# Summing the squared relations in TensorE's accumulators instead of on GpSimd, with a new order of layers 0 and 1

**Trace summary.** One profiled execution on the slowest core, in us unless ns is written; L12 is line 12 of the kernel. 1 busy time (PEld: TensorE's weight loads), 2 busy tenths in 40 slices (PEclk: granted clock), 3 DMA queues, 4 the chain that ended last, 5 costly groups with the idle time before them and its releaser, 6 DMA issues.

```text
span 280.2 us, 4765 instructions; the slowest of 8 cores (274.4 to 280.2 us)
## 1 busy us (share of the span) xinstructions
PE 265.2 (95%) x1626; PEld 215.2 (77%) x1626; DVE 211.2 (75%) x514; ACT 165.7 (59%) x355; POOL 100.5 (36%) x131
## 2 busy tenths in 40 slices
PE   7999899999999999999999999989879999999980
PEld 7888778978888888878888878768567787777770
DVE  0576698888869379781656849989939988999685
ACT  1695678476366342652224533368939999998610
POOL 1015957541310092000000001006533799666642
PEclk9999999999999999999999999998979999999997
DMA  7999300000000000000000000077730833810022
GB/s 187 292 325 319 116 2 2 0 2 0 0 2 1 0 2 0 0 0 2 0 0 0 2 0 1 2 167 183 177 77 18 207 80 77 193 35 1 2 77 75
DMA packets 7800, 18.41 MB, mean 66 GB/s; under 512 B 1504, under 2 KB 1760, under 8 KB 7520
## 3 DMA queue, kind: packets, MB, share of 16 engines
q1 hardware_dynamic: 7776, 18.10, 23.6%
HBM read 8.66 MB, written 1.05 MB: 35 GB/s over the span
## 4 chain that ended last, share of the span: by engine, by line
PE 73%; DVE 13%; SPq 3%; issue 3%; POOL 3%; DMA 2%; ACT 1%; POOLq 0%; DVEq 0%
PE ps L1507 13%; PE ps L1509 13%; PE ps L1508 13%; PE ps L1530 9%; PE ps L1771 9%; PE ps L1788 5%; PE ps L1759 4%; SPq L295 3%; DVE xn L1010 2%; PE ps L1552 2%; DMA adjT<-ra 2%; DVE fa L997 1%; PE ps L1706 1%; PE ps L1558 1%; POOL fa L332 1%
## 5 line engine op out<-in xcount | busy, mean ns | idle before, releaser
L396 POOL TENSOR_SCALAR sc<-sc,rsum 128x512 f32<-128x512 f32 x64 | 43.3, 695 | 25.7 <-DVE rsum L1133 25.7
L633 ACT ACTIVATE sc<-sc,nmax 128x512 f32<-128x512 f32 x64 | 45.8, 720 | 1.4 <-DVE nmax L1127 1.4
L344 POOL TENSOR_TENSOR rstd<-veps,mhalf 128x2 f32<-128x2 f32 x14 | 10.3, 737 | 91.3 <-DVE veps L1092 81.6
L1127 DVE CUSTOM_DVE_ANT_0 sc<-ps,mask 128x512 f32<-128x512 f32 x64 | 41.6, 680 | 0.6 <-issue 0.6
L1771 PE MATMUL ps<-ident,sc 128*128 128x128 f32 x256 | 34.5, 277 | 0.0
L1771 PEld LDWEIGHTS ps<-ident,sc 128*128 128x128 f32 x256 | 29.6, 142 | 5.8 <-issue 1.6
L1530 PE MATMUL ps<-adjT,ra 128*128 128x512 f32 x128 | 31.6, 398 | 0.3 <-DVE ra L1041 0.3
L1530 PEld LDWEIGHTS ps<-adjT,ra 128*128 128x128 f32 x128 | 23.7, 188 | 6.4 <-DVE ra L1041 0.8
L982 DVE TENSOR_TENSOR ra<-ps,ra 128x512 fp32r<-128x512 f32 x20 | 13.4, 688 | 19.4 <-ACT ra L549 19.4
L549 ACT CAST ra<-ps 128x512 fp32r<-128x512 f32 x20 | 11.4, 584 | 22.4 <-PE ps L1530 20.4
L1139 DVE COPY fa<-ps 128x512 f32<-128x512 f32 x24 | 16.5, 686 | 5.8 <-PE ps L1771 5.6
(11 more groups left out here) (199 smaller groups left out, 691.3 us busy)
## 6 DMA issues: line engine op xcount, KB each, us to landing
ra<-ra SPq DMA_DIRECT2D x32, 128.0 KB, 2.4
adjT<-ra SPq DMA_DIRECT2D x32, 128.0 KB, 2.4
sc<-in_w_T SPq DMA_DIRECT2D x3, 512.0 KB, 16.8
fa<-in_x_T SPq DMA_DIRECT2D x2, 512.0 KB, 8.6
adj_n<-in_adj SPq DMA_DIRECT2D x1, 1024.0 KB, 10.1
mask<-in_adj_T SPq DMA_DIRECT2D x1, 1024.0 KB, 13.8
fa<-in_x SPq DMA_DIRECT2D x2, 512.0 KB, 16.8
mask<-in_qkv SPq DMA_DIRECT2D x1, 768.0 KB, 4.1
```

Of the source, the lines that this page charges most:

```text
L396: pool.tensor_scalar(SC[:, s % RING], SC[:, s % RING], rsum[:, s:s + 1], 1.0, ALU.mult, ALU.mult).then_inc(nrm, 1)
L633: nc.scalar.activation(SC[:, s % RING], SC[:, s % RING], ACT.Exp, bias=nmax[:, s:s + 1], scale=-1.0, accum_out=esum[:, s:s + 1]).then_inc( ...
L1127: nc.vector.tensor_tensor_reduce(out=SC[:, s % RING], in0=ps[:, scores_of(g) + u], in1=mask[:, 2 * pair + u], scale=-1.0, scalar=3.0e38, o ...
```

**Timings so far.**

- time, median of 3 runs: 280.31 us (279.63 to 280.46)
- profiled execution: its own time / span of the slowest core: 282.08 us / 280.2 us
- spans of the eight cores: 274.4 to 280.2 us
- granted TensorE clock, slowest core: 0.982
- busy, share of the span: TensorE, VectorE, ScalarE, GpSimd: 95%, 75%, 59%, 36%
- TensorE busy from 0 to 20 us: 18.41 us
- TensorE busy from 20 to 30, 30 to 40, 40 to 50, 50 to 60 us: 9.53, 9.03, 9.68, 10.00 us
- TensorE busy from 60 to 100, 100 to 120, 120 to 174 us: 39.84, 20.00, 53.77 us
- GpSimd additions of squares: four in `squares`, two in `all_squares`: median 1314 ns and 1286 ns each

**Computes.**

```python
# layer 0
rel = adjacency.T * (q @ k.T)                       # 512 x 512
rel = rel / norm(rel, axis=2, keepdims=True)        # root of the sum of squares of each row
x = layernorm(x + rel @ v)
# layer 1
norm_adj = adj * deg_inv_sqrt[:, None] * deg_inv_sqrt[None, :]
x = layernorm(x + norm_adj @ (x @ weight) + bias)
# layer 2: three steps of a gated graph network; layer 3: masked attention with 8 heads
x = layernorm(x + gated_steps(x, adj))
x = layernorm(x + attention(x, adj))
```

**Modification.** GpSimd's functions `squares` and `all_squares` go. TensorE's `squares` waits for ScalarE's squares themselves and runs four accumulating matmuls per column, one for each row tile, where it ran one. The calls of layers 0 and 1 stand in another order on GpSimd, ScalarE, VectorE and TensorE; the lists of layer 2 behind its first step and of layer 3 are as before. The first hunks, of GpSimd's functions and its list, are shown, then parts of TensorE's.

```diff
-            def squares(b, c):
-                gp.wait_ge(sq_f[b], c + 1)
-                pool.tensor_tensor(REL[b][:, 2 * c], REL[b][:, 2 * c], REL[b][:, 2 * c + 1], ALU.add).then_inc(sq_s[b], 1)
-
-            def all_squares(b):
-                gp.wait_ge(sq_s[b], 2)
-                pool.tensor_tensor(REL[b][:, 0], REL[b][:, 0], REL[b][:, 2], ALU.add).then_inc(sq_s[b], 1)
-
...
             constants()
             degree_roots()
-            squares(0, 0)
-            squares(0, 1)
-            all_squares(0)
             w4_sum()
+            w3_sum()
             row_norms(0)
-            w3_sum()
             w3_less_w4()
             rstd_of(0, 0, 0)
             rstd_of(0, 0, 1)
             w1_low()
-            w5_sum()
-            squares(1, 0)
             plus_bias(0, 0)
             plus_bias(0, 1)
-            squares(1, 1)
-            all_squares(1)
+            w5_sum()
...
             def squares(b):
                 if b == 1:
                     pe.wait_ge(va_l[1], 1)
-                pe.wait_ge(sq_s[b], 3)
+                pe.wait_ge(sq_f[b], 2)
                 for s in range(NT):
-                    ins = mm(ps[:, 4 * b, s:s + 1], REL[b][:, 0, s * P:(s + 1) * P], ones1[:, :], start=True, stop=True)
+                    for t in range(NT):
+                        ins = mm(ps[:, 4 * b, s:s + 1], REL[b][:, t, s * P:(s + 1) * P], ones1[:, :],
+                                 start=t == 0, stop=t == NT - 1)
                 ins.then_inc(ssq_ps[b], 1)
...
             values_0(0, 0)
-            values_0(0, 1)
             gram(0, 0)
             gram(0, 1)
+            values_0(0, 1)
             gram(0, 2)
             gram(0, 3)
...
             o_of(0, 0)
             o_of(0, 1)
+            squares(0)
             o_of(0, 2)
-            squares(0)
-            gram(1, 0)
             o_of(0, 3)
             flag()
+            gram(1, 0)
             gram(1, 1)
             gram(1, 2)
             gram(1, 3)
             values_0(1, 0)
+            values_0(1, 1)
             lo_words = flag_value()
-            values_0(1, 1)
             t_of(0)
```

More of the change, by code:

```diff
@@ L431, in _ @@
             row_norms(1)
-            wq_scaled()
             rstd_of(0, 1, 0)
@@ L440, in _ @@
             direct_low("wv")
+            wq_scaled()
             direct_low("wo")
@@ L655, in _ @@
             row_sum(1)
[L656 to L659, removed]
             row_sum(2)
             row_sum(3)
+            xT_hi(1, 0)
+            values_hi(0, 0)
+            xT_hi(1, 1)
+            rel_hi(0, 0)
+            values_hi(0, 1)
             adjacency(0)
             adjacency(1)
-            rel_hi(0, 0)
             rel_hi(0, 1)
@@ L677, in _ @@
             x1s_hi(0, 0)
+            gate_weights("u3")
+            x1s_hi(0, 1)
             rel_hi(1, 0)
-            rel_hi(1, 1)
-            x1s_hi(0, 1)
             values_hi(1, 0)
             values_hi(1, 1)
-            rel_squares(1, 0)
+            rel_hi(1, 1)
             x1_norm(0, 0)
@@ L686, in _ @@
             t_hi(0, 0)
+            rel_squares(1, 0)
             t_hi(0, 1)
             rel_squares(1, 1)
-            gate_weights("u3")
-            gate_weights("w5")
             centred_squares(1, 0, 0)
@@ L693, in _ @@
             x2_hi(0, 0)
-            gate_weights("u5")
+            gate_weights("w5")
             x2_hi(0, 1)
@@ L697, in _ @@
             first_h(0, 1)
+            gate_weights("u5")
             a_hi(0, 0, 0)
@@ L706, in _ @@
             x1_norm(1, 0)
-            x1_norm(1, 1)
             t_hi(1, 0)
             t_hi(1, 1)
+            x1_norm(1, 1)
             centred_squares(1, 1, 0)
@@ L712, in _ @@
             x2_hi(1, 0)
+            z_tanh(0, 0, 0)
             x2_hi(1, 1)
@@ L716, in _ @@
             hv_tanh(0, 0, 0)
-            z_tanh(0, 0, 0)
             hv_tanh(0, 0, 1)
+            direct_hi("wk")
             z_tanh(0, 0, 1)
+            a_hi(1, 0, 0)
             h_hi(0, 0, 0)
-            a_hi(1, 0, 0)
             a_hi(1, 0, 1)
             h_hi(0, 0, 1)
+            direct_hi("wv")
             hn_hi(0, 0, 0)
             hn_hi(0, 0, 1)
+            direct_hi("wo")
             a_hi(0, 1, 0)
             a_hi(0, 1, 1)
[L728 to L731, removed]
             r_tanh(1, 0, 0)
@@ L735, in _ @@
             r_tanh(0, 1, 1)
+            direct_hi("wq")
             z_tanh(1, 0, 0)
@@ L1187, in _ @@
             y_lo(0, 1)
+            degrees()
             xT_lo(1, 0)
+            rel_of(0, 0)
             xT_lo(1, 1)
@@ L1191, in _ @@
             values_lo(0, 1)
[L1192 to L1195, removed]
             rel_of(0, 1)
             rel_lo(0, 0)
+            degree_roots()
             rel_lo(0, 1)
+            adjacency_low(0)
+            adjacency_low(1)
+            gate_weights("w4")
+            squares_copy(0)
             y_lo(1, 0)
             y_lo(1, 1)
-            squares_copy(0)
-            adjacency_low(1)
-            gate_weights("w4")
+            low_flag()
             mean_0(0, 0)
-            low_flag()
             mean_0(0, 1)
             squared_sums(0, 0, 0)
+            bias_columns()
             squared_sums(0, 0, 1)
@@ L1211, in _ @@
             rel_of(1, 0)
+            scaled_x1(0, 1)
             x1s_lo(0, 0)
+            x1s_lo(0, 1)
             rel_of(1, 1)
-            scaled_x1(0, 1)
+            values_lo(1, 0)
             rel_lo(1, 0)
-            x1s_lo(0, 1)
+            values_lo(1, 1)
             rel_lo(1, 1)
-            values_lo(1, 0)
-            values_lo(1, 1)
-            bias_columns()
             t_lo(0, 0)
             t_lo(0, 1)
-            gate_weights("wd")
-            gate_weights("u3")
             mean_1(0, 0)
@@ L1228, in _ @@
             squared_sums(1, 0, 1)
-            const_row()
             norm_1(0, 0)
             norm_1(0, 1)
+            gate_weights("wd")
+            gate_weights("u3")
             gate_weights("w5")
@@ L1234, in _ @@
             x2_lo(0, 1)
+            const_row()
+            h_lo(0, 0, 0)
+            h_lo(0, 0, 1)
             squares_copy(1)
             gate_weights("u5")
-            h_lo(0, 0, 0)
             mean_0(1, 0)
             mean_0(1, 1)
-            h_lo(0, 0, 1)
+            a_lo(0, 0, 0)
             squared_sums(0, 1, 0)
-            a_lo(0, 0, 0)
+            a_lo(0, 0, 1)
             squared_sums(0, 1, 1)
-            a_lo(0, 0, 1)
             scaled_x1(1, 0)
@@ L1249, in _ @@
             r_times_h(0, 0, 0)
+            r_times_h(0, 0, 1)
             t_lo(1, 0)
             t_lo(1, 1)
-            r_times_h(0, 0, 1)
             mean_1(1, 0)
@@ L1260, in _ @@
             x2_lo(1, 1)
+            z_times_h(0, 0, 0)
             h_lo(1, 0, 0)
             h_lo(1, 0, 1)
-            z_times_h(0, 0, 0)
             new_h(0, 0, 0)
+            h_lo(0, 1, 0)
+            a_lo(1, 0, 0)
+            a_lo(1, 0, 1)
             z_times_h(0, 0, 1)
             new_h(0, 0, 1)
-            h_lo(0, 1, 0)
             h_lo(0, 1, 1)
-            a_lo(1, 0, 0)
-            a_lo(1, 0, 1)
             hn_lo(0, 1, 0)
@@ L1854, in _ @@
             u5_of(0, 0, 0)
+            wd_of(0, 0, 0)
             u5_of(0, 0, 1)
-            wd_of(0, 0, 0)
             first_hT(1, 0)
@@ L1861, in _ @@
             u3_of(1, 0, 0)
+            u3_of(0, 1, 0)
             u3_of(1, 0, 1)
@@ L1864, in _ @@
             hn_of(0, 0, 1)
-            u3_of(0, 1, 0)
+            w4_of(1, 0, 0)
+            w4_of(1, 0, 1)
             u3_of(0, 1, 1)
             a_of(0, 1)
-            w4_of(1, 0, 0)
-            w4_of(1, 0, 1)
             w5_of(1, 0, 0)
-            w5_of(1, 0, 1)
             w4_of(0, 1, 0)
@@ L1875, in _ @@
             w5_of(0, 1, 1)
+            w5_of(1, 0, 1)
             wd_of(1, 0, 0)
```

**Outcome.** Change in run time: +4.1%.

The changed kernel takes 291.88 us (median of 4 runs, 291.49 to 292.72) beside 280.16 us of the kernel before: a ratio of 1.0408, 95% interval 1.0377 to 1.0440. That is 11.7 us, where 3.5 us were forecast.

What follows compares the result with a forecast made beforehand. TensorE, nearly always busy and running its queue in order, was taken as the bound. 280.3 + 5.1 for added matmuls - 2.0 for waits + 0.4 for a new wait gave 283.8 us, 8 times in 10 between 281.6 and 285.9 us.

Steps and rivals of the forecast that it cites:

- the net cost that was forecast: Whole kernel: added matmuls 5.1 us, less waits 2.0 us, plus a new wait 0.4 us; 3.5 us forecast.
- TensorE sets the pace: Where the change acts, TensorE is busy 38.2 of 40 us, then 113.6 of 114; added work moves everything behind it.
- The price of the added matmuls: Column sums of squares, both batches: three more sets of four matmuls cost 2.7 and 2.4 us, together 5.1 us.
- The waits that go: TensorE's waits for GpSimd's chain, the flag and two low parts vanish: 1.9 us, 2.0 us with small gaps.
- GpSimd's sum: Only the first batch's chain of GpSimd additions held TensorE up, by 0.5 us; that wait goes.
- two low parts: TensorE's waits for low parts of the tiles, 0.3 and 0.2 us, which the new order can take away.
- the wait for the flag: A TensorE wait of 0.9 us that the new order can take away.
- A new wait: Batch 0's gather, behind batch 1's relations: its chain starts later behind longer squares, adding 0.4 us.
- the sum's silence on the clock: One-column matmuls of the squares were priced by operand load, paid again per row tile: 5.1 us, without a clock term.

**Why the direction was right and the size was wrong.**

The main cause of the measured 11.7 us is the granted clock of TensorE: long runs of matmuls with one output column brought it from 1.00 to half on all eight cores, twice in a pass (in a second profile of the same kernel once on one core and twice on seven). With the same 32 matmuls made 128 columns wide and nothing else changed but the copy of the result, the clock stayed at 1.00 from 20 to 80 us on all cores, and the kernel was 1.41% slower than before and no longer 4.08%. About two thirds of the loss, some 7.5 of 11.7 us by the ratios (8.4 by the medians), are therefore the clock. The other third is near the net cost that was forecast.

Step by step:

- TensorE sets the pace, so that added work moves everything behind it. This held. In the changed kernel an ordinary core, one whose loads were not late, shows TensorE busy for all of 20 to 70 us.
- The price of the added matmuls, forecast as 5.1 us from the four-matmul sets of before. This held at full clock: sixteen matmuls took 3.50 us in either batch on an ordinary core, beside 0.9 and 0.8 us for four, so 5.3 us more.
- The waits that go, forecast as 2.0 us with the small gaps and put down for the most part to the new order. The waits for GpSimd's sum, for the flag and for two low parts are all gone on an ordinary core, but not by the order alone. With only one row tile summed in the new order, the wait for the flag was back with 0.7 to 1.5 us, and TensorE waited 1.2 us ahead of the gather; the longer squares fill what were waits. With GpSimd's additions put back into the new order, TensorE waited 3.9 us for them and the kernel took 290.54 us.
- A new wait, put at 0.4 us because the relations of batch 1 now lie ahead of the gather of batch 0. They lay there in the kernel before as well, and no such wait shows on an ordinary core; the wait that did come, 1.6 us ahead of the first squares, came on one late core.
- The net of these, forecast as 3.5 us, is close to what the wide matmuls show: 285.0 beside 281.72 us, 3.3 us. Part of that agreement is chance: on the middle of the eight cores layers 0 to 2 took 2.3 us longer than before and layer 3, where no cost was forecast, 1.9 us.
- The step that failed is the sum's silence on the clock. It took the price of a matmul with one output column from rows in which the clock was 1.00 and put only its slot into the sum ("it is the operand load that is paid"). In those rows the run of such matmuls was 0.9 us long. A run of 3.5 us had a second price, on the work behind it: on an ordinary core the products next in line were spaced 0.21 us where 0.12 us is normal. Such a core spent 6.8 us at half clock, about 3.4 us of lost work.
- The forecast read one core, but the slowest of eight sets the time. In the changed kernel a core whose loads came late waited 1.55 us ahead of its first squares, then ran the sixteen matmuls partly at half clock, in 5.90 us, and spent 13.8 us at half clock, about 6.9 us of lost work. The middle core lost 6.3 us over layers 0 to 2, this one about 10 us. With the wide matmuls such a late core still waited 1.6 us, but at full clock, and its span was 283.1 us and not 289.7 us. Late loads alone did not do this: in the kernel before, a core that began its first large products at 11.4 us took 163.0 us for layers 0 to 2, no longer than the others, and in a second profile of the changed kernel two cores began at 10.9 us, of which one waited 1.6 us and took 173.9 us, the other did not wait and took 170.3 us.

The order is not needed for the loss: with the old order kept and only the sum moved, the kernel took 289.21 us beside 281.72 us, with the clock falling on every core.

The Trainium skill, page "TensorE: Matmul & The Clock Gate", section "HAM oscillation — how this bites in real kernels", tells how a wait between bursts of matmuls lets the clock fall. The new order with GpSimd's additions agrees, with 0.66 of the clock about a wait of 3.9 us; on an ordinary core of the changed kernel the clock fell with TensorE busy throughout, and there the measurement decides.

The 1.6 us wait goes with two small VectorE operations that stood between the two calls which make the low parts of the first relations, and that took 1.26 and 1.20 us instead of 0.16 us each on that core. With those operations moved behind both calls, at least one of them was slow on each of the eight cores and none waited there; the four cores that can be compared took 167.0 to 169.1 us for layers 0 to 2. What the move is worth in the time of the kernel was not measured.

Three things stay open. What makes the low clock last 3.4 us after a run on one core and about 7 us on another, where neither waited, was not settled. Long runs are not the only thing that brings it down: with one row tile summed, in runs of 0.9 us, it still fell for 3.4 us on two of four cores, near a wait of 1.2 us. And layer 3, whose matmuls the change leaves alone, took 1.2 us longer on the middle core (104.8 beside 103.6 us, from its first transpose to the end). That is not the clock: from 170 to 275 us it stood at 1.00 on all eight cores of the changed kernel, while each core of the kernel before spent 1.6 to 6.9 us of that stretch at half clock. The cause was not found.

**What to carry to other kernels.**

A reduction put on TensorE as matmuls with one output column can be paid twice: once in slots, and once in the clock of the dense work behind it, though the engine shows as busy without a gap. Before such a sum goes on TensorE, look at the length of the run and not at the price of one; here, streaming 128 columns instead of one cost nothing (3.49 beside 3.50 us) and kept the clock up. And read the slowest core: on the one core that waited, 1.6 us just ahead of such a run, the low clock lasted 13.8 us, where half of the cores had 6.8 us.

**What was not expected of the hardware.**

- The granted clock fell to half on a TensorE that was busy all the time, after 3.5 us of fp32 matmuls with one moving column (32 records, 0.11 us apart). The same records with 128 moving columns took 3.49 us and the clock stayed at 1.00.
- On VectorE two operations on 128 x 4 elements took 1.26 and 1.20 us instead of 0.16 us each, each ending with a GpSimd addition that ran beside it.
